# One-core cross-attention and FFN stack: first loads in order of need, and new instruction orders on all engines

## The chip, the cores and the metric

The kernel runs on one core of one Trainium2 chip. The metric is the device time of one execution in microseconds (us); the kernel before takes 190.49 us (median of 3 runs, 190.47 to 190.52). One further execution was profiled; it took 191.22 us itself, of which 189.4 us lie between its first and its last instruction (its span).

## What is computed

`x` is 16 x 256 tokens of 128 numbers (float32), `ctx` 16 x 64 keys of 128. Four layers follow each other, each reading a layer norm of `x` (without weights) and adding to `x`:

```python
# A: attention with a trilinear similarity
Sim = (xn @ w1)[:, :, None] + (ctx @ w2)[:, None, :] + einsum(xn * w3, ctx) + b_sim
hq  = softmax(Sim, axis=2) @ ctx
hc  = softmax(max(Sim, axis=2), axis=1) @ xn            # one vector for each batch
x   = x + concat([xn, hq, xn * hq, xn * hc]) @ W_qv + b_qv
# B: 64 units of 16 inner values each
s   = layernorm(x) @ Win + bin
x   = x + (einsum(relu(s[..., None] * W1 + b1), W2) + b2) @ Wout + bout
# C: plain attention, keys ctx @ WK.T, values ctx @ WV.T, queries layernorm(x) @ WQ.T
x   = x + softmax(q @ k.T / sqrt(128)) @ v
# D: ternary weights (sign and threshold at half the mean magnitude), 512 hidden
h   = gelu(layernorm(x) @ absmean(W_fc).T)
x   = x + (layernorm(h) * ln_w + ln_b) @ absmean(W_proj).T
```

## The kernel before

The 16 batches are taken as 8 groups of 2 (`g` = 0 to 7); a group is 512 tokens, held as four tiles of 128 x 128 in `X`. For each group the four layers A, B, C and D run as chains of small steps, and the groups overlap: while group 0 is in layer D, group 5 may be in layer B. Every step is a helper (`xT_A(g)`, `scores(...)`, `norm(...)`, `units(g, i)`) that waits on counting semaphores, issues a few instructions and increments a semaphore. Each engine executes its helpers strictly in the order in which they are written out by hand at the end of its block; there is no loop and no scheduler at run time. A step whose wait isn't met holds up all that is written behind it on that engine.

The five blocks and their lists:

- SyncE (SP, list from line 262) issues all large loads on one queue: `load_x(g)` (256 KB, one group of `x`), `load_keys_transposed(half)` (`cT`, 256 KB), `load_keys(half)` (`CTX`, 256 KB), `wqv` (256 KB), `pack1` (192 KB: weights of the keys, of the queries, and a bias), `pack2` (448 KB: values' weights, `Wout`, `Win` and more), `wfc` and `wpj` (256 KB each). After them it issues the stores.
- GpSimd (POOL, from line 343) makes constants, the inverse roots (`rstd`, two instructions each), normalises the softmax (`normalise`), adds biases (`add_bout`, `add_out_bias`) and part of the squares (`add_squares_23`).
- ScalarE (ACT, from line 537) loads `cols` on its own queue, then does exponentials, the 64 `units`, `gelu`, squares and most copies out of PSUM. `similarity_keys(half)` (line 437) scales `cT`; `keys_by_w2(half)` (line 453) copies the product of `cT` with `w2`; `evac_xT` (line 468) copies transposed tokens.
- VectorE (DVE, from line 971) does statistics (`stats`, `aggregate`), `norm` (line 782, four instructions a group), row maxima, the small steps of layer A's second softmax (`tile_max`, `tile_max_diagonal`, `batch_max`, `batch_shift`, `batch_sum`, `batch_scale`, `batch_mean`, `fold_mean`), `product`, the residual sums, `centre_query_weights` (line 886), `key_outputs` (line 881), and `square(0..1, c)` and `residual_out` of layer D.
- TensorE (PE, from line 1566) starts with `warm_up(6)`, products of ones that nobody reads; then `keys_times_w2(0)` (line 1452, waits for `cols` and `cT` half 0), `warm_up(4)`, `outputs_of_keys(0)` (line 1460, waits for `wqv`), `xT_A(0)` (line 1302, transposes the normalised tokens) and so on. A float32 product is two passes, so that 4 products show as 8 instructions.

For each group of layer A the work goes from engine to engine: `norm` (DVE), `xT_A` (PE), `evac_xT` (ACT), `scores` (PE, needs `simkey` from `similarity_keys`), `key_term` and `row_max_A` (DVE, needs `rkey` from `keys_by_w2`), `turn_max` (PE), `tile_max` and `tile_max_diagonal` (DVE), `spread_max` (PE), `batch_max` and `batch_shift` (DVE), `batch_exps` (ACT), `batch_sums` (PE). Near line 1720 the end of layers B and C of groups 6 and 7 meets the start of layer D: `up(1, 0)` (line 1528) waits for `residual_out(0, 0)` (DVE, line 968), `xT_C(7)` (line 1320) waits for `residual_C(6)` (DVE, line 871).

Of the kernel before, what the change touches and what calls it, by code (L numbers as in the profile page):

```python
# [20 lines left out]
def xattn_ffn_stack(nc, x, ctx_in, ctxT, cols_in, wqv_in, pack1_in, pack2_in, wfc_in, wpj_in, out):  # L21
# [4 lines left out]
    HC = HID // P  # L26
# [5 lines left out]
    with ExitStack() as es:  # L32
# [213 lines left out]
        def _(sp):  # L246
# [15 lines left out]
            load_x(1)  # L262
            load_x(0)
            load_keys_transposed(0)
            load_x(2)
            sp.dma_start(wqv[:, :, :], wqv_in.rearrange("p (k n) -> p k n", k=4)).then_inc(ld["wqv"], 16)
            load_keys_transposed(1)
            sp.dma_start(wfc[:, :], wfc_in).then_inc(ld["wfc"], 16)
            load_x(7)
            load_x(5)  # L270
            sp.dma_start(pack1[:, :], pack1_in).then_inc(ld["pack1"], 16)
            load_keys(1)
            load_x(4)
            load_x(3)
            load_keys(0)
            load_x(6)
            sp.dma_start(wpj[:, :, :], wpj_in.rearrange("p (c d) -> p c d", c=HC)).then_inc(ld["wpj"], 16)
            sp.dma_start(pack2[:, :], pack2_in).then_inc(ld["pack2"], 16)
# [5 lines left out]
        def _(pool):  # L284
# [63 lines left out]
            normalise(A, pA, rsA, aA, 1)  # L348
            rstd(B, nB, 0)
            rstd(A, nA, 3)  # L350
            normalise(A, pA, rsA, aA, 2)
            rstd(B, nB, 1)
            rstd(A, nA, 4)
            add_bout(0)
            rstd(A, nA, 5)
            add_bout(1)
            normalise(A, pA, rsA, aA, 3)
            rstd(B, nB, 2)
            add_bout(2)
            rstd(C, nC, 0)  # L360
            rstd(A, nA, 6)
            rstd(A, nA, 7)
            normalise(A, pA, rsA, aA, 4)
            rstd(B, nB, 3)
            normalise(C, pC, rsC, aC, 0)
            add_bout(3)
            weights_below(0)
            rstd(C, nC, 1)
            weights_below(1)
            normalise(A, pA, rsA, aA, 5)  # L370
            normalise(C, pC, rsC, aC, 1)
            rstd(Dd, nD, 0)
            rstd(B, nB, 4)
            add_bout(4)
            rstd(C, nC, 2)
            rstd(Dd, nD, 1)
            normalise(A, pA, rsA, aA, 6)
            rstd(B, nB, 5)
            normalise(C, pC, rsC, aC, 2)
            add_bout(5)  # L380
# [4 lines left out]
            rstd(Dd, nD, 2)  # L385
            rstd(C, nC, 4)
            add_bout(6)
# [17 lines left out]
            rstd(Dd, nD, 5)  # L405
# [3 lines left out]
            rstd(Dd, nD, 6)  # L409
# [3 lines left out]
            add_squares_23(4)  # L413
            add_out_bias(4)
            rstd_hidden(3)
            add_squares_23(5)
            rstd_hidden(4)
            add_out_bias(5)
            add_out_bias(6)
            rstd_hidden(5)  # L420
            add_squares_23(6)
# [6 lines left out]
        def _(act):  # L428
            def load_columns():
                act.dma_start(cols[:, :], cols_in).then_inc(ld["cols"], 16)  # L430
# [112 lines left out]
            evac_xT(A, xTA_ps(1), xTA, 1)  # L543
            exps_A(0)
# [4 lines left out]
            weight_sums()  # L549
            projected_keys(0)  # L550
            evac_aT(A, aTA_ps(1), aTA, 1)
            evac_xT(A, xTA_ps(2), xTA, 2)
            exps_A(2)
            evac_xT(B, xTB_ps, xTB, 0)
            key_values(0)
            projected_keys(1)
            batch_exps(2)
            evac_aT(A, aTA_ps(2), aTA, 2)
# [4 lines left out]
            evac_xT(A, xTA_ps(3), xTA, 3)  # L563
            units(0, 4)
            units(0, 5)
            units(0, 6)
            units(0, 7)
# [4 lines left out]
            batch_exps(3)  # L572
            units(1, 0)
            units(1, 1)
# [3 lines left out]
            evac_xT(A, xTA_ps(4), xTA, 4)  # L578
# [3 lines left out]
            evac_xT(C, xTC_ps, xTC, 0)  # L582
            units(1, 7)
            exps_A(4)
            evac_xT(B, xTB_ps, xTB, 2)
            exps_C(0)
            batch_exps(4)
            unit_sums(1)
            units(2, 0)
            evac_aT(A, aTA_ps(4), aTA, 4)  # L590
            units(2, 1)
# [5 lines left out]
            evac_xT(A, xTA_ps(5), xTA, 5)  # L597
# [3 lines left out]
            exps_A(5)  # L601
            evac_xT(B, xTB_ps, xTB, 3)
            unit_sums(2)
            exps_C(1)
            batch_exps(5)
            units(3, 0)
            units(3, 1)
            evac_aT(C, aTC_ps, aTC, 1)
            units(3, 2)
            evac_aT(A, aTA_ps(5), aTA, 5)  # L610
            units(3, 3)
            evac_xT(A, xTA_ps(6), xTA, 6)
            units(3, 4)
            units(3, 5)
            fold_norm_weight()
            evac_xT(C, xTC_ps, xTC, 2)
            units(3, 6)
            units(3, 7)
            exps_A(6)
            evac_xT(B, xTB_ps, xTB, 4)  # L620
            exps_C(2)
            batch_exps(6)
            unit_sums(3)
            units(4, 0)
            evac_aT(A, aTA_ps(6), aTA, 6)
            units(4, 1)
            units(4, 2)
            evac_aT(C, aTC_ps, aTC, 2)
            units(4, 3)
            evac_xT(A, xTA_ps(7), xTA, 7)  # L630
            units(4, 4)
            units(4, 5)
            units(4, 6)
            units(4, 7)
            evac_xT(C, xTC_ps, xTC, 3)
            exps_A(7)
            evac_xT(B, xTB_ps, xTB, 5)
            exps_C(3)
            unit_sums(4)
            units(5, 0)  # L640
            evac_aT(C, aTC_ps, aTC, 3)
            units(5, 1)
            batch_exps(7)
            units(5, 2)
            evac_aT(A, aTA_ps(7), aTA, 7)
            units(5, 3)
            units(5, 4)
            units(5, 5)
            evac_xT(C, xTC_ps, xTC, 4)
# [1196 lines left out]
```

## Time and profile before

| | us |
|---|---|
| median of 3 runs | 190.49 |
| the profiled execution itself | 191.22 |
| its span, first to last instruction | 189.4 |
| TensorE (PE) busy | 176.5 |
| VectorE (DVE) busy | 148.9 |
| ScalarE (ACT) busy | 140.8 |
| GpSimd (POOL) busy | 94.7 |

The profile names each instruction by engine, line of the kernel, operation and tiles. "Busy" sums instructions; matmuls are pipelined and their ends are modelled, so a busy PE is not PE at its peak. The granted TensorE clock is 2.4 GHz at share 1.00 and 1.2 GHz at half of it. A bracket behind a row of the timeline says how long the engine stood idle before it and who ended that.

### The profile page before, as it was taken

How to read it: one execution, taken by the hardware profiler on the slowest of the kernel's cores; microseconds unless marked ns; L12 is line 12 of the kernel's file. 1: busy time of each engine (PE TensorE's matmuls, PEld its weight loads, DVE VectorE, ACT ScalarE, POOL GpSimd, SP SyncE). 2: the span in 40 equal slices, each digit the busy share in tenths (PEclk: the TensorE clock that was granted, in tenths of full speed). 3: DMA queues.
4: the chain of work that ended last, by engine and by line, in shares of the span. 5: the costliest groups of instructions: out<-in, count | busy, mean ns of one | idle time of the engine just before them, and what ended most of it. 6: DMA issues, size and time to landing. Idle time of an engine off the chain costs nothing.

```text
span 189.4 us, 4373 instructions
## 1 busy us (share of the span) xinstructions
PE 176.5 (93%) x1378; PEld 136.3 (72%) x1378; DVE 148.9 (79%) x617; ACT 140.8 (74%) x343; POOL 94.7 (50%) x128
## 2 busy tenths in 40 slices
PE   6699999999999999999999999998889999999980
PEld 5488896876778768757957596594576877788870
DVE  0937999897996979987989759889886989685562
ACT  0535816867979798999789799999779979586700
POOL 2503124753566378364243705267654597458372
PEclk9999999999999999999999999999999999999997
DMA  5992000000000000000000000000100010111103
GB/s 166 333 382 93 3 0 0 5 0 2 3 0 2 0 3 2 2 3 0 0 5 0 0 3 2 0 0 5 55 0 0 3 55 3 59 55 59 41 15 111
DMA packets 5814, 6.97 MB, mean 37 GB/s; under 512 B 544, under 2 KB 4768, under 8 KB 5792
## 3 DMA queue, kind: packets, MB, share of 16 engines
q1 hardware_dynamic: 5648, 6.69, 10.4%
q8 instruction: 11, 0.18, 0.4%
q14 instruction: 11, 0.09, 0.2%
q10 hardware_dynamic: 144, 0.02, 0.1%
HBM read 4.60 MB, written 2.10 MB: 35 GB/s over the span
## 4 chain that ended last, share of the span: by engine, by line
PE 78%; DVE 8%; POOL 4%; issue 3%; DMA 2%; ACT 1%; POOLq 1%; SPq 0%; DVEq 0%; ACTq 0%
PE ps L1562 10%; PE ps L1414 8%; PE ps L1341 7%; PE ps L1425 7%; PE ps L1403 4%; PE ps L1432 4%; PE ps L1404 4%; PE ps L1377 4%; PE ps L1528 3%; PE ps L1529 3%; DMA cT<-in_ctxT 2%; PE ps L1444 2%; PE ps L1388 2%; PE ps L1311 2%; DVE xnD L782 2%
## 5 line engine op out<-in xcount | busy, mean ns | idle before, releaser
L505 ACT ACTIVATE u<-ps,b_s,cols 128x512 f32<-128x512 f32 x64 | 46.8, 796 | 3.3 <-PE ps L1414 3.3
L1562 PEld LDWEIGHTS ps<-wc,gel 128*128 128x128 f32 x256 | 32.2, 191 | 3.7 <-issue 1.1
L1562 PE MATMUL ps<-wc,gel 128*128 128x129 f32 x256 | 34.0, 276 | 0.0
L522 ACT ACTIVATE gel<-ps 128x512 f32<-128x512 f32 x32 | 18.9, 600 | 5.6 <-PE ps L1529 4.4
L1425 PE MATMUL ps<-u,pack 128*32 128x512 f32 x128 | 16.9, 605 | 0.0
L308 POOL TENSOR_TENSOR aA<-pA,rsA 128x256 f32<-128x256 f32 x8 | 4.9, 612 | 22.7 <-DVE rsA L812 22.7
L1414 PE MATMUL ps<-xTB,pack 128*128 128x512 f32 x32 | 15.8, 615 | 0.1
L475 ACT ACTIVATE pA<-simA,mxA 128x64 f32<-128x64 f32 x32 | 10.7, 337 | 5.5 <-DVE mxA L796 5.5
L527 ACT ACTIVATE sq<-gel 128x512 f32<-128x512 f32 x24 | 14.5, 633 | 0.2
L335 POOL TENSOR_TENSOR sq<-sq 128x512 f32<-128x512 f32 x8 | 10.5, 1316 | 8.0 <-ACT sq L527 4.6
L1528 PE MATMUL ps<-hiD,wfc_q 128*128 128x512 f16 x32 | 12.2, 381 | 1.4 <-DVE X L968 1.4
L485 ACT ACTIVATE pC<-ps,shC,rstdC 128x64 f32<-128x64 f32 x32 | 12.5, 405 | 0.4 <-DVE shC L807 0.3
L1403 PE MATMUL ps<-w,xTA 128*128 128x128 f32 x64 | 12.5, 278 | 0.2 <-DVE w L850 0.2
L317 POOL TENSOR_TENSOR xb<-X,bout 128x512 f32<-128x512 f32 x8 | 10.3, 1291 | 4.7 <-DVE X L867 4.7
L330 POOL TENSOR_TENSOR rsE<-vc,neg_half 128x4 f32<-128x4 f32 x8 | 9.3, 1168 | 6.2 <-DVE vc L962 6.2
L1404 PE MATMUL ps<-wqv,prodT 128*128 128x128 f32 x64 | 12.4, 275 | 0.0
L325 POOL TENSOR_TENSOR xe<-X,out_bias 128x512 f32<-128x512 f32 x8 | 11.1, 1389 | 2.5 <-DVE X L968 2.5
L1529 PE MATMUL ps<-loD,wfc_q 128*128 128x512 f16 x32 | 12.1, 379 | 0.0
L968 DVE SCALAR_TENSOR_TENSOR X<-ps,rsE,xe 128x128 f32<-128x128 f32 x32 | 9.4, 341 | 3.3 <-POOL rsE L330 3.3
L782 DVE TENSOR_SCALAR xnD<-X,mvD,rstdD 128x128 f32<-128x128 f32 x32 | 10.9, 402 | 0.0
L1414 PEld LDWEIGHTS ps<-xTB,pack 128*128 128x128 f32 x32 | 5.4, 190 | 7.5 <-issue 5.0
L782 DVE TENSOR_SCALAR xnB<-X,mvB,rstdB 128x128 f32<-128x128 f32 x32 | 10.0, 376 | 0.9 <-POOL rstdB L303 0.9
(154 smaller groups left out, 466.0 us busy)
## 6 DMA issues: line engine op xcount, KB each, us to landing
X<-in_x SPq DMA_DIRECT2D x8, 256.0 KB, 5.6
out<-X SPq DMA_DIRECT2D x8, 256.0 KB, 2.1
cT<-in_ctxT SPq DMA_DIRECT2D x2, 256.0 KB, 4.8
CTX<-in_ctx SPq DMA_DIRECT2D x2, 256.0 KB, 5.9
pack<-in_pack SPq DMA_DIRECT2D x1, 448.0 KB, 6.9
wqv<-in_wqv SPq DMA_DIRECT2D x1, 256.0 KB, 4.9
wfc<-in_wfc SPq DMA_DIRECT2D x1, 256.0 KB, 5.2
wpj<-in_wpj SPq DMA_DIRECT2D x1, 256.0 KB, 6.4
```

What stands on the lines that cost most here:

```text
L505: act.activation(u[:, c, :], s_ps[be], ACT.Relu, bias=b1_s[:, c:c + 1], scale=col(C_U1 + c)).then_inc(B["u"], 1)
L522: act.activation(gel[g % 2][:, c, :], bank((KP, KQ)[c % 2]), ACT.Gelu).then_inc(Dd["gel"], 1)
L527: act.activation(sq[g % 2][:, c, :], gel[g % 2][:, c, :], ACT.Square).then_inc(Dd["sqA"], 1)
L782: last = dve.tensor_scalar(xn[g % 2][:, k * P:(k + 1) * P], xtile(g, k), n["mv"][:, g, k, 0:1], n["rstd"][:, g, k:k + 1], ALU.subtract, AL ...
L1341: last = pe.matmul(dst[:, t * P + b * SK:t * P + (b + 1) * SK], xt[g % 2][:, k * P:(k + 1) * P], keys[:, g * P + b * SK:g * P + (b + 1) * SK],
L1403: pe.matmul(o, xTA[g % 2][:, k * P:(k + 1) * P], w14[g % 2][:, b, :], start=False, stop=False, skip_group_check=True)
L1404: last = pe.matmul(o, prodT[g % 2][:, k * P:(k + 1) * P], wqv[:, 2, :], start=False, stop=True, skip_group_check=True)
L1414: last = pe.matmul(s_ps[be], win[:, be, :], xTB[g % 2][:, :], start=True, stop=True, skip_group_check=True)
L1425: last = pe.matmul(g_ps[32 * i:32 * i + 32, :], usum[:, 4 * be + j, :], u[:, 4 * be + j, :], start=r == 0, stop=r == 1, skip_group_check=True)
L1528: pe.matmul(o, wfc_q[:, c * P:(c + 1) * P], hiD[g % 2][:, :], start=True, stop=False, skip_group_check=True)
L1529: pe.matmul(o, wfc_q[:, c * P:(c + 1) * P], loD[g % 2][:, :], start=False, stop=True, skip_group_check=True).then_inc(Dd["fc_mm"], 1)
L1562: last = pe.matmul(o_pair[pair_of(g)][:, k // 2, k % 2, :], gel[g % 2][:, c, k * P:(k + 1) * P], wc[:, c, :], start=c == 0, stop=c == HC - ...
```

## The change

No instruction, wait, tile or size is changed; every list has the same steps as before, in another order. The loads on SP:

```diff
-            load_x(1)
             load_x(0)
             load_keys_transposed(0)
+            sp.dma_start(wqv[:, :, :], ...).then_inc(ld["wqv"], 16)
+            load_x(1)
+            sp.dma_start(pack1[:, :], pack1_in).then_inc(ld["pack1"], 16)
+            load_keys(0)
+            load_keys_transposed(1)
+            sp.dma_start(pack2[:, :], pack2_in).then_inc(ld["pack2"], 16)
             load_x(2)
-            sp.dma_start(wqv[:, :, :], ...).then_inc(ld["wqv"], 16)
-            load_keys_transposed(1)
+            load_x(3)
+            load_keys(1)
             sp.dma_start(wfc[:, :], wfc_in).then_inc(ld["wfc"], 16)
+            sp.dma_start(wpj[:, :, :], ...).then_inc(ld["wpj"], 16)
+            load_x(4)
+            load_x(5)
+            load_x(6)
             load_x(7)
...
```

The starts of the lists of ACT, DVE and PE:

```diff
             load_columns()
+            keys_by_w2(0)
             similarity_keys(0)
-            similarity_keys(1)
             evac_xT(A, xTA_ps(0), xTA, 0)
-            keys_by_w2(0)
+            exps_A(0)
+            evac_xT(A, xTA_ps(1), xTA, 1)
             keys_by_w2(1)
...
+            unit_biases()
             stats(A, nA, 0)
-            unit_biases()
             aggregate(A, nA, 0)
+            norm(A, nA, xnA, 0)
             stats(A, nA, 1)
+            centre_query_weights()
             aggregate(A, nA, 1)
-            norm(A, nA, xnA, 0)
-            stats(A, nA, 2)
-            norm(A, nA, xnA, 1)
             key_outputs(0)
             key_term(0)
             row_max_A(0)
+            norm(A, nA, xnA, 1)
             tile_max(0)
+            stats(A, nA, 2)
+            row_scale(A, smA, rsA, 0)
             tile_max_diagonal(0)
+            key_outputs(1)
             batch_max(0)
...
             outputs_of_keys(0)
+            weights_of_keys()
             xT_A(0)
+            scores(A, xTA, simkey, scA(0), 0)
+            project_keys(0)
+            outputs_of_keys(1)
+            turn_max(0)
+            xT_A(1)
             keys_times_w2(1)
-            scores(A, xTA, simkey, scA(0), 0)
-            xT_A(1)
-            weights_of_keys()
-            turn_max(0)
-            outputs_of_keys(1)
             spread_max(0)
             scores(A, xTA, simkey, scA(1), 1)
...
```

The lists are rearranged in this way all along, up to about step `norm(Dd, 7)` of the last group. Around the start of layer D, on DVE and on POOL:

```diff
             square_sums(0)
             residual_C(5)
-            stats(C, nC, 6)
             token_square_sums(0)
-            aggregate(C, nC, 6)
+            norm(Dd, nD, xnD, 3)
+            hidden_var(0)
             stats(Dd, nD, 5)
-            hidden_var(0)
-            aggregate(Dd, nD, 5)
             hidden_var_eps(0)
             row_max_C(6)
             row_shift_C(6)
-            norm(Dd, nD, xnD, 3)
             residual_out(0, 0)
-            row_scale(C, smC, rsC, 6)
+            norm(Dd, nD, xnD, 4)
             low_half(2)
             residual_out(0, 1)
+            row_scale(C, smC, rsC, 6)
+            aggregate(Dd, nD, 5)
             residual_B(7)
...
+            add_bout(7)
+            add_out_bias(0)
             rstd(C, nC, 5)
             add_squares_23(0)
             normalise(C, pC, rsC, aC, 5)
             rstd(Dd, nD, 4)
-            add_out_bias(0)
+            add_out_bias(1)
             rstd(C, nC, 6)
             rstd_hidden(0)
-            add_bout(7)
             normalise(C, pC, rsC, aC, 6)
-            add_out_bias(1)
-            add_out_bias(2)
+            rstd(Dd, nD, 5)
             rstd(C, nC, 7)
             add_squares_23(1)
             normalise(C, pC, rsC, aC, 7)
-            rstd(Dd, nD, 5)
+            add_out_bias(2)
...
```

On DVE `square_sums(3)` now stands ahead of the last normalisation, `norm(Dd, 7)`, and `square_sums(4)` behind it:

```diff
+            norm(Dd, nD, xnD, 6)
             low_half(5)
             residual_out(2, 0)
+            square_sums(3)
+            residual_out(2, 1)
             add_squares_01(4)
-            norm(Dd, nD, xnD, 6)
-            square_sums(3)
             token_square_sums(3)
-            residual_out(2, 1)
+            add_squares(4)
+            norm(Dd, nD, xnD, 7)
             hidden_var(3)
-            add_squares(4)
+            hidden_var_eps(3)
+            square_sums(4)
             low_half(6)
...
```

## Rows read from the trace of the kernel before

**Rows 1.** The page's first part: busy us of each engine, share, instructions.
```profile
PE 176.5 (93%) x1378; PEld 136.3 (72%) x1378; DVE 148.9 (79%) x617; ACT 140.8 (74%) x343; POOL 94.7 (50%) x128
```

**Rows 2.** Busy time by window: stretch, length, engines' busy us, clock, DMA, GB/s.
```profile
10.00:15.00 5.00, 5.00 (x29) 4.28 (x28) 1.22 (x3) 1.75 (x3) 0.00 (x0) 1.00 1.07 385
...
20.00:25.00 5.00, 5.00 (x47) 4.67 (x46) 4.80 (x23) 3.12 (x13) 0.61 (x1) 1.00 0.01 3
```

**Rows 3.** Timeline of SP's queue, the first issues: start, us, line.
```profile
0.72 0.95 SPq L248 DMA_DIRECT2D X<-in_x  x2
1.72 0.46 SPq L256 DMA_DIRECT2D cT<-in_ctxT  x1
```

**Rows 4.** DMA issues of 0.6:1.1 and of 1.7:2.1: size, us to landing.
```profile
X<-in_x SPq DMA_DIRECT2D x1, 256.0 KB, 3.0
...
cT<-in_ctxT SPq DMA_DIRECT2D x1, 256.0 KB, 4.6
```

**Rows 5.** Timeline of PE and ACT from 0 to 17: start, us, engine, line.
```profile
1.79 2.93 PE L1495 MATMUL ps<-ones 128*128 128x128 f32 x12 [1.79 <-POOL m4d L293]
...
6.35 1.28 ACT L437 ACT_TABLE_LOAD   x1 [6.35 <-DMA cT<-in_ctxT]
...
6.41 2.04 PE L1452 MATMUL ps<-cT,cols 128*128 128x512 f32 x2 [1.69 <-DMA cT<-in_ctxT]
...
7.64 1.52 ACT L437 ACTIVATE simkey<-cT,cols 128x512 f32<-128x512 f32 x2
...
9.95 1.91 PE L1460 MATMUL ps<-wqv,cT 128*128 128x128 f32 x8
...
12.51 1.07 PE L1452 MATMUL ps<-cT,cols 128*128 128x512 f32 x2
12.76 0.60 ACT L468 ACTIVATE xTA<-ps 128x512 f32<-128x512 f32 x1 [3.60 <-PE ps L1302]
13.25 1.26 ACT L453 ACTIVATE rkey<-ps,cols 128x512 f32<-128x512 f32 x2
...
13.50 1.08 PE L1341 MATMUL ps<-simkey,xTA 128*128 128x64 f32 x8
...
15.62 0.27 PE L1365 MATMUL ps<-ident,mxA 128*4 128x128 f32 x1 [0.37 <-DVE mxA L796]
...
15.73 1.06 PE L1460 MATMUL ps<-wqv,cT 128*128 128x128 f32 x8
```

**Rows 6.** Timeline of DVE from 8 to 11.
```profile
8.33 0.86 DVE L770 BATCH_NORM_STATS2 statsA<-X 128x6 f32<-128x128 f32 x4
9.11 1.10 DVE L782 TENSOR_SCALAR xnA<-X,mvA,rstdA 128x128 f32<-128x128 f32 x4
```

**Rows 7.** Timelines of DVE, POOL and PE where layer D begins.
```profile
130.47 2.07 DVE L782 TENSOR_SCALAR xnD<-X,mvD,rstdD 128x128 f32<-128x128 f32 x4
...
130.82 1.39 POOL L317 TENSOR_TENSOR xb<-X,bout 128x512 f32<-128x512 f32 x1
...
133.21 0.38 PE L1528 MATMUL ps<-hiD,wfc_q 128*128 128x512 f16 x1 [1.45 <-DVE X L968]
...
133.80 2.50 POOL L325 TENSOR_TENSOR xe<-X,out_bias 128x512 f32<-128x512 f32 x2
...
135.34 1.50 DVE L932 TENSOR_TENSOR sq<-gel 128x512 f32<-128x512 f32 x1
...
138.36 0.63 PE L1320 MATMUL ps<-ident,X 128*128 128x128 f32 x4 [0.86 <-DVE X L871]
```

**Rows 8.** The same, where `square_sums(3)` comes.
```profile
159.03 2.13 DVE L782 TENSOR_SCALAR xnD<-X,mvD,rstdD 128x128 f32<-128x128 f32 x4
...
161.41 0.33 PE L1545 MATMUL ps<-ident,ssb 128*128 128x128 f32 x1 [0.64 <-DVE ssb L948]
```

**Rows 9.** Timeline of PE, its last instruction.
```profile
183.61 0.33 PE L1545 MATMUL ps<-ident,ssb 128*128 128x128 f32 x1
```

**Rows 10.** Line 782's instructions: min/median/max ns of one.
```profile
L782 DVE TENSOR_SCALAR xnD<-X,mvD,rstdD x32: 330/341/1357, 92.9 to 165.9; 128x128 f32<-128x128 f32 x32
```

More of the change, by code:

```diff
@@ L566, in _ @@
             units(0, 6)
+            batch_exps(3)
             units(0, 7)
@@ L577, in _ @@
             units(1, 3)
-            evac_xT(A, xTA_ps(4), xTA, 4)
+            evac_xT(C, xTC_ps, xTC, 0)
             units(1, 4)
@@ L1030, in _ @@
             batch_mean(2)
+            stats(A, nA, 4)
+            stats(B, nB, 1)
+            fold_mean(2)
+            aggregate(A, nA, 4)
+            aggregate(B, nB, 1)
+            stats(A, nA, 5)
+            key_term(3)
+            row_max_A(3)
+            aggregate(A, nA, 5)
+            product(2)
             norm(B, nB, xnB, 1)
-            stats(A, nA, 5)
-            product(2)
-            aggregate(A, nA, 5)
-            fold_mean(2)
+            tile_max(3)
+            unit_bias_output()
@@ L1083, in _ @@
-            weight_scales()
-            aggregate(C, nC, 1)
-            product(4)
             key_term(5)
             row_max_A(5)
+            aggregate(C, nC, 1)
+            residual_C(0)
+            product(4)
+            tile_max(5)
             stats(Dd, nD, 0)
-            quantise(0)
+            norm(A, nA, xnA, 6)
+            tile_max_diagonal(5)
+            norm(B, nB, xnB, 3)
             row_max_C(1)
-            tile_max(5)
             row_shift_C(1)
-            row_scale(A, smA, rsA, 5)
@@ L1579, in _ @@
             batch_sums(0)
-            aT(A, aA, aTA_ps(0), 0)
             turn_max(1)
-            project_keys(0)
+            attended(0)
             spread_max(1)
-            attended(0)
+            project_keys(1)
+            outA(0)
+            aT(A, aA, aTA_ps(1), 1)
+            xT_A(2)
             batch_sums(1)
-            aT(A, aA, aTA_ps(1), 1)
-            outA(0)
-            xT_A(2)
+            scores(A, xTA, simkey, scA(2), 2)
             attended(1)
-            scores(A, xTA, simkey, scA(2), 2)
+            turn_max(2)
@@ L1591, in _ @@
             values_of_keys(0)
+            spread_max(2)
             outA(1)
-            turn_max(2)
-            project_keys(1)
+            batch_sums(2)
             xT_B(0)
-            spread_max(2)
+            aT(A, aA, aTA_ps(2), 2)
             unit_bias_through_output()
-            aT(A, aA, aTA_ps(2), 2)
+            xT_A(3)
             inner(0)
-            batch_sums(2)
+            scores(A, xTA, simkey, scA(3), 3)
             attended(2)
-            xT_A(3)
             values_of_keys(1)
+            turn_max(3)
@@ L1604, in _ @@
+            outA(2)
+            spread_max(3)
             sum_units(0, 0)
-            scores(A, xTA, simkey, scA(3), 3)
-            outA(2)
-            turn_max(3)
+            batch_sums(3)
             xT_B(1)
             sum_units(0, 1)
-            spread_max(3)
             inner(1)
-            batch_sums(3)
+            xT_A(4)
+            outB(0)
             aT(A, aA, aTA_ps(3), 3)
-            outB(0)
-            xT_A(4)
+            scores(A, xTA, simkey, scA(4), 4)
+            xT_C(0)
@@ L1616, in _ @@
             attended(3)
             sum_units(1, 0)
-            xT_C(0)
-            scores(A, xTA, simkey, scA(4), 4)
-            outA(3)
             turn_max(4)
             scores(C, xTC, projkey, scC, 0)
+            spread_max(4)
+            outA(3)
             xT_B(2)
             sum_units(1, 1)
-            spread_max(4)
+            batch_sums(4)
             inner(2)
-            aT(A, aA, aTA_ps(4), 4)
+            xT_A(5)
             outB(1)
             aT(C, aC, aTC_ps, 0)
-            batch_sums(4)
+            aT(A, aA, aTA_ps(4), 4)
@@ L1631, in _ @@
+            scores(A, xTA, simkey, scA(5), 5)
             outC(0)
             attended(4)
+            sum_units(2, 0)
+            turn_max(5)
             xT_C(1)
-            xT_A(5)
-            sum_units(2, 0)
+            outA(4)
+            scores(C, xTC, projkey, scC, 1)
+            spread_max(5)
             sum_partitions()
-            scores(A, xTA, simkey, scA(5), 5)
-            scores(C, xTC, projkey, scC, 1)
             sum_units(2, 1)
             xT_B(3)
-            turn_max(5)
@@ L1642, in _ @@
-            outA(4)
-            spread_max(5)
+            batch_sums(5)
             inner(3)
-            batch_sums(5)
-            aT(C, aC, aTC_ps, 1)
-            outB(2)
             aT(A, aA, aTA_ps(5), 5)
             xT_A(6)
+            outB(2)
+            aT(C, aC, aTC_ps, 1)
+            scores(A, xTA, simkey, scA(6), 6)
             outC(1)
@@ L1652, in _ @@
             sum_units(3, 0)
-            scores(A, xTA, simkey, scA(6), 6)
+            turn_max(6)
             xT_C(2)
             outA(5)
-            turn_max(6)
+            spread_max(6)
             scores(C, xTC, projkey, scC, 2)
-            spread_max(6)
             xT_B(4)
```

472 lines of the change are left out of this document (224 added, 248 removed).

## The prediction, as it went on record

> **What bounds the kernel now.** I read the busy shares first: TensorE is busy 176.5 of 189.4 us [rows 1], all others are well below. So I looked for the 12.9 us in which it is not: 6.41 us before its first product that is of use, less 2.93 us of warm-up that lies in there, then nothing but small gaps until 131.8, then gaps of 1.45, 0.86 and 0.64 us [rows 7, 8], and 5.5 us of tail from 183.9 to 189.4 behind its last matmul [rows 9]. By windows it has no gap at all from 20 to 25, with VectorE at 4.80 of 5 beside it [rows 2]: the two are nearly equally full in the early part. The set of instructions is fixed by the change, so PE's work is fixed. The time can only move through (a) when the first product starts, (b) how long PE runs at the low clock, (c) gaps in PE's list, (d) the tail.
>
> **The start of PE.** `keys_times_w2(0)` starts at 6.41, released by `cT` [rows 5]. `cT` half 0 is SP's third issue, at 1.72, and takes 4.6 us; the first issue, a group of `x` of the same 256 KB at 0.72, takes 3.0 [rows 3, 4]. In the changed list `x` 0 is first and `cT` half 0 second, issued at about 1.2. Best, it takes what the first issue took and lands at 1.2 + 3.1 = 4.3; worst, it keeps its own 4.6 and lands at 5.8. I take 4.4, as a place in the queue nearer to the first one; then PE is free of warm-up only at 1.79 + 2.93 = 4.7 [rows 5], and the product starts at about 4.6. That is 1.8 us earlier; with the worst end it is 0.5.
>
> A rule of the Trainium skill bears on this ("DMA: Bandwidth & Descriptors", Why a DMA increments its semaphore by 16): a transfer runs on up to 16 DMA engines that finish independently, and the waiter needs all of them. By it a late landing belongs to whichever engine was slow at that moment, so the lag would fall on the third issue, now `wqv`. By that rule the term is 1.8, and if the lag belongs to `cT` it is 0.5; the rows of before can't tell the two apart.
>
> **The other loads.** From 10 to 15 us they come in at 385 GB/s [rows 2], 0.68 us for 256 KB. By it, and with the one lag before it, `wqv` (third) lands at 6.3 and is needed about 3.5 us after the first product begins, at 8; `x` 1 (fourth) at 7, `pack1` at 7.6, needed by `weights_of_keys` at 9; `CTX` 0 at 8.3, `cT` half 1 at 9, needed at 12; `x` 2 (ninth, behind 448 KB of `pack2`) at 10.6, needed by VectorE at about 13.7. The rest is in by 16 as before, and its users come after 20. Each of these costs nothing while that cover stands; `x` 2 has the least that matters, 3 us, and if it were 3 us later every us more would hold up VectorE's whole list.
>
> **The low clock.** The granted clock is listed at 1.00 throughout [rows 2], but the same four products of `cT` and `wqv` take 1.91 us at 9.95 and 1.06 at 15.73 [rows 5]: PE ran at 1.2 GHz then and at 2.4 GHz from about 12.6, where `keys_times_w2(1)` takes 1.07 against 2.04 for the other half. So 6.2 us, from 6.41 to 12.6, ran at half speed, which costs 3.1. In the changed kernel the warm-up's end (4.7) and the first product (4.6) touch, where a gap of 1.69 lay [rows 5]. If the clock rises as long after the first product as before, the cost stays 3.1: term 0. If it rises as long after the start of the warm-up as it did behind the first product (1.79 + 6.2 = 8.0), 3.4 us run low and cost 1.7: term -1.4. A loss is as far away: a gap that I find below comes near 10 us, and if it kept the clock low as the gap of 1.69 may have, the cost would be up to 1.4 more. I take -1.0, nearer to the joined case, as nothing then separates the two runs.
>
> The skill states it so ("TensorE: Matmul & The Clock Gate", What's actually happening): the throttled state is the default and activity releases it. By it the joined activity gives the -1.4; the row with the gap agrees that the warm-up alone did not do it.
>
> **New gaps in PE's list at the start.** Walking the new lists by durations of before:
> - ACT's first step is now `keys_by_w2(0)`, which waits for the product. Its table load (1.28, in rows 5 right behind `cT`) moves behind that wait: 4.6 + 2.04 = 6.6, table to 7.9, `rkey` (1.26 / 2) to 8.6, `simkey(0)` (1.52 / 2) to 9.3. Before, `simkey` was ready at 9.16 and used at 13.50. It is still ready before `xTA(0)`.
> - PE: `warm_up(4)` and `outputs_of_keys(0)` (the same eight instructions of 128 x 128, 1.91 at the low clock, of which 0.2 overlap what follows) bring it to 9.2 or 10, `weights_of_keys` and `xT_A(0)` to about 10.2. `scores(0)` stands right behind `xT_A(0)` and must wait for the copy `evac_xT(0)` (0.60) and its hand-overs: a gap of 0.75. Before, `keys_times_w2(1)` (1.07) covered it [rows 5].
> - DVE: `norm(1)` (1.10), and `stats(2)` (0.86) [rows 6] now stand between `row_max_A(0)` and `tile_max_diagonal(0)`, the chain that `xT_A(1)` and `spread_max(0)` wait for: PE has `project_keys(0)` and `outputs_of_keys(1)` (1.0 each) in front of it, and I find gaps of 0.3 and 0.3. Further on `product(0)` stands late for `outA(0)` (0.25), and `fold_mean(1)`, `tile_max(2)`, `product(1)` ahead of `tile_max_diagonal(2)` (0.85). Sum 2.45, less the one gap of 0.37 that before has there [rows 5]: +2.1. Bounds: 0.4 (only the first is real) to 3.0.
>
> Start in all: -1.8 - 1.0 + 2.1 = -0.7.
>
> **The middle, 30 to 125.** PE has no gap there before, so a new order can only keep that or lose. VectorE's idle of early (1.22 busy of 5 from 10 to 15 [rows 2]) is now filled with `norm(1)` and `stats(2)`, so it enters the stretch about 2 us ahead and is less likely to hold PE. I take +0.1, bounds 0 to 1.5.
>
> **The start of layer D.** PE waits 1.45 at 133.21 for `residual_out(0, 0)`, which stood behind `norm(Dd, 3)`. This took 2.07, with POOL's `xb` beside it from 130.82 [rows 7], where the four take 1.10 undisturbed [rows 6, 10]. In the new list `norm(Dd, 3)` is ahead of `hidden_var(0)`, and `residual_out(0, 0)` waits for `rsE` from POOL instead; both would be ready at about 131.7: the gap of 1.45 goes. But `norm(Dd, 4)` now stands between the two halves of `residual_out(0)`, and `up(1, 1)` waits for the second: I find a gap of 0.5 there, and ScalarE's table load for `gelu(1, 0)` ends no earlier than before, so that some 0.4 to 0.7 of the gain is lost again. The second gap (0.86 at 138.36) waits for `residual_C(6)`, behind a `square` of 1.50 beside POOL's two `xe` (2.50) [rows 7]; other squares take 0.68. With `add_out_bias(1)` moved ahead and `(2)` back, this square has no POOL beside it: -0.8, of which PE sees 0.4. I take -1.0 for both, bounds -2.3 (both gone) and +0.5 (`norm(Dd, 4)` at 2.1 us in its new place).
>
> The skill names the mechanism ("SBUF — State Buffer", shared port pair): VectorE in a two-port mode and GpSimd lock each other out for whole instructions. The rows agree: single instructions of line 782 reach 1.357 us where the median is 0.341 [rows 10].
>
> **The end.** PE waits 0.64 for `ssb` behind a `norm` of 2.13 [rows 8]. `square_sums(3)` is now ahead of `norm(Dd, 7)`, but `square_sums(4)` behind it: -0.2, bounds -0.6 to +0.6. The tail has the same steps: 0.
>
> **Sum.** -0.7 + 0.1 - 1.0 - 0.2 = -1.8. The profiled execution took 191.22, so it would take 189.4; the median of the runs is 0.73 below it, which gives 190.49 - 1.8 = 188.7.
>
> **Rivals.**
> 1. Larger gain: clock up at 8.0 and of the start's gaps only the 0.75: -1.8 - 1.4 + 0.4 = -2.8, with -0.7 later: 187.0. For it: VectorE is ahead there. Against: each gap came from a list where DVE's steps stand in the way.
> 2. The loads were hidden anyway: PE's earlier start is given back to the early chain through VectorE (gaps 3.0, no clock term: +1.2), and layer D gains 1.0: 190.6, no change. For it: VectorE is at 4.80 of 5 from 20 to 25.
> 3. Slower: the lag belongs to `cT`. It lands at 5.8, and a gap of 1.2 behind the warm-up remains, so the clock term is 0. The table load behind the product then puts `simkey` at 10.7 and, with PE's list at the low clock, `xTA` at 13.3: `scores(0)` starts at 13.45, as before (13.50 [rows 5]), but with `keys_times_w2(1)` (0.86) still to do. That and the later gaps (1.7 less 0.37) make +2.2 at the start, less 0.2 for `weights_of_keys` already done; D and the end give back 1.0 as in the forecast's lower half: +1.0, 191.5. It decides once the landing is later than about 5.2: then the clock term and the first gain no longer pay for the gaps. That the middle alone loses more than 1.8 has the same sign.
>
> **Chances.** Forecast and its near values 0.46, rival 1 0.18, rival 2 0.16, rival 3 and its like 0.20. A measurement can tell 0.2%, 0.38 us, from no change. Faster 0.67, same 0.11 (most of rival 2), slower 0.22. The range 186.9 to 191.3 takes in all but the far ends of rivals 1 and 3; the forecast's own is 187.6 to 189.9.
>
> **What would show it.** The first `keys_times_w2` row at 4.6 and released by nothing but the warm-up; the products of line 1460 at 9.95 against 15.73: whether the first of them is short now; a gap before the first row of line 1341; gaps before lines 1369 and 1403 until 30; no gap of 1.45 before line 1528 near 131; the `square` of line 932 at 0.68. It is wrong if PE's first product starts after 5.5, if PE shows gaps between 40 and 120, or if the clock rises as late as 12.6.

## The result, and the profile after

The changed kernel takes 185.95 us (median of 4 runs, 185.74 to 186.22) against 190.50 (4 runs, 190.47 to 191.58): ratio 0.9748, 95% interval 0.9711 to 0.9785, 4.55 us faster. Forecast were 188.7 and a range down to 186.9: the direction was right, the gain was two and a half times the forecast and lies outside the range. The intervals of the ratios, here and below, use only the fast runs of each kernel, those within 1.5% of its fastest, so a ratio need not equal that of the medians, which are of all runs. The four runs of before here are all at 190.47 or above; over 13 runs on another chip its median is 190.16 and the gain 4.4 (experiment 2). The profiled execution took 185.85 us with a span of 184.0, against 191.22 and 189.4.

The page of the changed kernel, first part, answers to [rows 1]:

```profile
PE 174.1 (95%) x1378; PEld 134.9 (73%) x1378; DVE 146.3 (80%) x617; ACT 140.7 (76%) x343; POOL 93.8 (51%) x128
```

PE has the same 1378 instructions and yet is busy 2.4 us less. The tail is as long as before: 5.45 us behind the last matmul, which now ends at 178.55. So the 5.4 us of span split into 1.7 us less idle in front of the first product, 2.4 us less busy time, and 1.3 us less of gaps. The timeline of PE (and the steps of ACT and DVE beside it) at the start shows the first two, against [rows 5]:

```profile
1.79 2.93 PE L1495 MATMUL ps<-ones 128*128 128x128 f32 x12 [1.79 <-POOL m4d L293]
4.51 1.92 PE L1452 MATMUL ps<-cT,cols 128*128 128x512 f32 x2
6.22 1.21 PE L1495 MATMUL ps<-ones 128*128 128x128 f32 x8
7.27 1.06 PE L1460 MATMUL ps<-wqv,cT 128*128 128x128 f32 x8
...
8.38 0.60 PE L1302 MATMUL ps<-ident,xnA 128*128 128x128 f32 x4
9.83 1.08 PE L1341 MATMUL ps<-simkey,xTA 128*128 128x64 f32 x8 [0.85 <-ACT xTA L468]
```

The first product starts at 4.51 with no wait in front of it. It is still long (1.92), but the eight warm-up instructions behind it take 1.21 where they took 1.91, and the four products of line 1460 take 1.06 where they took 1.91: the clock went from 1.2 to 2.4 GHz at about 6.5 instead of 12.6. The only gap in these rows is the forecast one before `scores(0)`.

The landings, of the issues of 1.15:1.6 and 1.7:2.1, against [rows 4]:

```profile
cT<-in_ctxT SPq DMA_DIRECT2D x1, 256.0 KB, 3.0
...
wqv<-in_wqv SPq DMA_DIRECT2D x1, 256.0 KB, 4.9
```

`cT` as second issue takes 3.0 us, and it is `wqv`, now third, that takes 4.9. The issues behind the third are as long in both traces (4.7 to 5.2 for the next two of 256 KB). The late part of PE, all its marked gaps from 110 on, against [rows 7, 8]:

```profile
125.59 1.10 PE L1341 MATMUL ps<-projkey,xTC 128*128 128x64 f32 x8 [0.25 <-ACT xTC L468]
129.60 1.16 PE L1432 MATMUL ps<-pack,accB 128*128 128x128 f32 x8 [0.51 <-ACT accB L510]
138.58 0.43 PE L1539 MATMUL ps<-sq,ones 128*32 128x128 f32 x8 [0.25 <-DVE sq L943]
```

Gaps of 1.45, 0.86 and 0.64 are gone; those of 0.25 before line 1341 and 0.51 before line 1432 are new, both waits for ScalarE. On DVE the steps that had stood beside POOL's sums now run undisturbed:

```profile
127.30 0.61 DVE L968 SCALAR_TENSOR_TENSOR X<-ps,rsE,xe 128x128 f32<-128x128 f32 x2
127.82 1.11 DVE L782 TENSOR_SCALAR xnD<-X,mvD,rstdD 128x128 f32<-128x128 f32 x4
...
131.49 0.69 DVE L932 TENSOR_TENSOR sq<-gel 128x512 f32<-128x512 f32 x1
```

### The profile page after: what moved, and what is told of

It is laid out like the page before. It is cut to its first block, busy times and chain, and to the rows that moved or that the text cites. A ratio compares the mean times of both kernels' runs of the same rounds, so it can differ in the third digit from the quotient of the medians.

```text
span 184.0 us, 4373 instructions
## 1 busy us (share of the span) xinstructions
PE 174.1 (95%) x1378; PEld 134.9 (73%) x1378; DVE 146.3 (80%) x617; ACT 140.7 (76%) x343; POOL 93.8 (51%) x128
## 4 chain that ended last, share of the span: by engine, by line
PE 81%; DVE 6%; POOL 4%; issue 4%; ACT 3%; POOLq 1%; DVEq 0%; ACTq 0%
PE ps L1562 11%; PE ps L1414 8%; PE ps L1425 8%; PE ps L1341 7%; PE ps L1432 4%; PE ps L1403 4%; PE ps L1404 4%; PE ps L1377 4%; PE ps L1528 3%; PE ps L1529 3%; PE ps L1311 2%; PE ps L1444 2%; PE ps L1388 2%; PE ps L1320 2%; PE ps L1302 2%
## 5 line engine op out<-in xcount | busy, mean ns | idle before, releaser
L527 ACT ACTIVATE sq<-gel 128x512 f32<-128x512 f32 x24 | 15.0, 642 | 0.8 <-PE ps L1539 0.6
L1403 PE MATMUL ps<-w,xTA 128*128 128x128 f32 x64 | 12.6, 278 | 0.0
L325 POOL TENSOR_TENSOR xe<-X,out_bias 128x512 f32<-128x512 f32 x8 | 10.2, 1272 | 1.5 <-DVE X L968 1.5
L301 POOL TENSOR_TENSOR veC<-mvC,eps 128x4 f32<-128x4 f32 x8 | 2.5, 316 | 16.4 <-DVE mvC L775 16.4
L782 DVE TENSOR_SCALAR xnA<-X,mvA,rstdA 128x128 f32<-128x128 f32 x32 | 9.7, 366 | 1.4 <-POOL rstdA L303 1.4
L1403 PEld LDWEIGHTS ps<-w,xTA 128*128 128x128 f32 x64 | 9.9, 192 | 1.0 <-issue 0.7
L308 POOL TENSOR_TENSOR aC<-pC,rsC 128x256 f32<-128x256 f32 x8 | 5.0, 624 | 10.2 <-DVE rsC L812 10.1
```

Of the source, the lines that this page charges most:

```text
L527: act.activation(sq[g % 2][:, c, :], gel[g % 2][:, c, :], ACT.Square).then_inc(Dd["sqA"], 1)
L1403: pe.matmul(o, xTA[g % 2][:, k * P:(k + 1) * P], w14[g % 2][:, b, :], start=False, stop=False, skip_group_check=True)
```

## Experiments

**1. Each half alone, and early and late part alone.** Theory: most of the gain is the start (first product, clock), the rest the late gaps. Rival: the lists are what gains, the loads do little. All four are put together from whole lists or parts of them, all ten runs of each beside 31 runs of before on the same chip (median 189.9).

```diff
 # c1: SP's new list; GpSimd, ScalarE, VectorE, TensorE as before
 # c2: SP's list as before; the other four new
```

> SP's list of the changed kernel with the lists of before on all other engines. Start theory (the gain is the earlier first product and the earlier rise of TensorE's clock): the first product starts near 4.5 instead of 6.41, the clock is up near 6.5, and the time falls by 2 to 3.5 us against before (188.5 to 187); it is short of the whole 4.5 because stats(2) and stats of x 1 stand where x 2 and x 1 now land later. Orders theory (the new lists close gaps, the loads alone do little): within 1 us of before, since VectorE's old list is held by x 1 and x 2.

> SP's list of before with the new lists on all other engines. Start theory: first product at 6.4 as in before, clock up late, and key_outputs(0) and the two attended steps now wait for pack1 (10.9) and CTX half 0 (13.8): 190 to 192, little or no gain. Orders theory: 187 to 188.5, since the gaps at layer D still close.

Measured: c1 189.81 (ratio 1.0019, 0.9984 to 1.0053), c2 189.06 (1.0000, 0.9962 to 1.0038). Neither half has a gain that stands clear of the spread. c1 misses what the start theory expected, 2 to 3.5 us, and is where the rival had it, with the rival's reason (VectorE's old list is held by `x` 1 and `x` 2). Its first product does start at 4.64 and its products of line 1460 take 1.06 at 7.01, so the earlier start and clock that were expected of the loads are there. PE and DVE of c1, timeline from 4 to 13:

```profile
9.40 0.66 PE L1302 MATMUL ps<-ident,xnA 128*128 128x128 f32 x4 [1.33 <-DVE xnA L782]
...
12.54 0.66 PE L1302 MATMUL ps<-ident,xnA 128*128 128x128 f32 x4 [0.62 <-DVE xnA L782]
...
6.95 0.87 DVE L770 BATCH_NORM_STATS2 statsA<-X 128x6 f32<-128x128 f32 x4 [1.83 <-DMA X<-in_x]
...
10.59 0.87 DVE L770 BATCH_NORM_STATS2 statsA<-X 128x6 f32<-128x128 f32 x4 [1.25 <-DMA X<-in_x]
```

VectorE's old list takes statistics of group 1 before it normalises group 0, and those of group 2 before it normalises group 1. It stands 1.83 and 1.25 us before `x` 1 and `x` 2, and PE waits 1.33 and 0.62 for `xnA`. The loads' gain is there and is handed back by an in-order list that asks for what is now loaded late. c2 has the small late gaps of the new lists, but its first product waits for `cT` until 6.47 and its products of line 1460 still take 1.92 at 10.01. It is faster than the start theory had it (190 to 192) and slower than the rival (187 to 188.5).

```diff
 # c3: new loads, new lists up to batch_exps(3) / batch_mean(3) / batch_sums(3), before's after it
 # c4: before's loads and lists up to units(6, 4) / product(7) / outA(7), the new ones after it
```

> New loads and new lists up to batch_exps(3), batch_mean(3) and batch_sums(3), the lists of before from there on. Start theory: keeps 3 to 3.5 of the 4.5 us (187 to 187.5), with the old gaps of 1.45, 0.86 and 0.64 back. Orders theory: keeps at most 2 us.

> Everything of before up to outA(7), product of group 7 and units(6, 4), the new lists from there on. Start theory: the gaps of 1.45, 0.86 and 0.64 shrink to 1.2 in sum, as in the changed kernel, so -1.0 to -1.8 us (188.7 to 189.5). Orders theory: -2.5 us or more. If the early lists are what makes the late ones work: no gain.

Measured: c3 188.38 (187.83 to 189.07; ratio 0.9961, 0.9919 to 1.0003), c4 189.82 (187.54 to 190.63; 0.9997, 0.9946 to 1.0048). c3 is 1.5 us below before where the start theory expected 3 to 3.5; the rival, at most 2, is met, and the old late gaps are back as expected (1.59, 0.86 and 0.64). c4 gains nearly nothing where 1.0 to 1.8 were expected, which reads like its third case, that the late lists work only with the early ones. Part of c4 is its seam: PE, start and late gaps of c4:

```profile
6.11 2.05 PE L1452 MATMUL ps<-cT,cols 128*128 128x512 f32 x2 [1.39 <-DMA cT<-in_ctxT]
...
9.66 1.43 PE L1460 MATMUL ps<-wqv,cT 128*128 128x128 f32 x8
...
110.02 1.13 PE L1506 MATMUL ps<-wpj_v,ones 128*128 128x128 f32 x8 [0.88 <-DVE X L862]
...
129.23 0.99 PE L1341 MATMUL ps<-projkey,xTC 128*128 128x64 f32 x7 [0.25 <-ACT xTC L468]
```

0.88 us of wait for `residual_A(7)` is where the old list is joined to the new one. By its trace the late lists do close the late gaps with the old early lists in front of them, from 3.2 to 1.0 us without the seam. The other part, as far as is known, is the yardstick: the 31 runs of before lie in three groups, around 188.1 (7 runs), 189.5 to 190.7 (18) and 191.0 to 191.5 (6), and those of c4 as well (2, 6, 2). Against a kernel that jumps by 1 to 2 us from run to run, a part of 1 us can't be read off a median. That asked for the clock itself. Why the trace's 1.3 us do not show in c4's median was not settled.

**2. The clock.** Theory: before's groups are by when TensorE's clock rises; the changed kernel joins its warm-up to the first product and always gets an early rise. Rival: the change is worth the same whatever the clock does.

> The changed kernel once more, beside the others on one chip. Clock theory (before has several times, by when TensorE's clock rises; the changed kernel joins its warm-up to the first product and so always gets an early rise): all its runs lie within 0.6 us of each other, 185.7 to 186.3, while those of before spread over 187.9 to 191.5. Structure theory (the change is worth 4.5 us whatever the clock does): both spread alike.

Measured: 185.79, 4 runs from 185.70 to 186.13, beside 13 runs of before from 187.78 to 191.47 (median 190.16) on the same chip. The ratio is 0.9806 (0.9739 to 0.9872). The spread is 0.43 against 3.7 us, of 4 runs against 13.

```diff
-            warm_up(6)
+            warm_up(9)      # in the kernel before; nothing else
```

> The kernel before with warm_up(9) in place of warm_up(6): 18 instructions in place of 12, so the warm-up ends near 6.2, where the first product waits for cT at 6.3. Nothing else differs. Clock theory: the clock is up before or soon after 6.4 in every run, no product that is of use runs long at 1.2 GHz, and all runs are at the lowest times of before, 187.8 to 188.3. Structure theory: as before, 189.9 with the same spread.

Measured: 188.59, ten runs: eight from 188.10 to 188.72, one 189.12, one 190.66; ratio to the same 13 runs of before 0.9973 (0.9925 to 1.0021), medians 1.57 us apart. The interval takes in no change, so the time alone does not decide; eight of ten runs lie below 188.8, against four of before's thirteen. PE of c5:

```profile
1.79 3.83 PE L1495 MATMUL ps<-ones 128*128 128x128 f32 x18 [1.79 <-POOL m4d L293]
6.96 1.10 PE L1452 MATMUL ps<-cT,cols 128*128 128x512 f32 x2 [1.33 <-DMA cT<-in_ctxT]
7.89 1.05 PE L1495 MATMUL ps<-ones 128*128 128x128 f32 x8
...
11.05 1.08 PE L1341 MATMUL ps<-simkey,xTA 128*128 128x64 f32 x8
```

The eighteen warm-up instructions take 3.83, less than half as much again as the twelve (2.93): the last ones run at 2.4 GHz, and the first product takes 1.10 where [rows 5] have 2.04. Three more products of ones (six instructions), idle time before, bring nine of ten runs to 189.12 or less, eight of them into before's lowest group and its edge. The one at 190.66 has no trace; the theory says every run, so it isn't quite right. The warm-up ended at 5.62 and not at 6.2, and a gap of 1.33 us is still there. So this gap, behind the rise of the clock, did no harm; before's, of 1.69, came ahead of it.

The trace shows one thing more. `cT` landed later here: the first product starts at 6.96, where it starts at 6.41 in before's trace, 6.47 in c2's and 6.11 in c4's, all with the same first loads. So `cT` too moves the old kernel from run to run, by up to 0.85 us; with the new loads the first product starts between 4.37 and 4.65 in all ten traces. Line 1341 starts at 11.05, 2.45 us ahead of before's 13.50, although its first product is 0.55 later: the clock gave 3.0, the landing took back 0.55, and the two executions are 2.50 apart (188.72 against 191.22).

```diff
-            warm_up(6)
+            warm_up(3)      # in the changed kernel; nothing else
```

> The changed kernel with warm_up(3) in place of warm_up(6): the warm-up ends near 3.3 and 1.0 us is idle before the first product at 4.3. Clock theory: the clock rises later in some or all runs, by up to 3.4 us, which adds 0.5 to 1.7 us (186.5 to 187.7) and spreads the runs. Structure theory: the product starts 0.2 us earlier, time 185.7 to 186.0, no spread.

Measured: 187.36 (186.97 to 187.96), 1.57 us more than the changed kernel beside it. PE of c6:

```profile
1.79 1.65 PE L1495 MATMUL ps<-ones 128*128 128x128 f32 x6 [1.79 <-POOL m4d L293]
4.37 2.04 PE L1452 MATMUL ps<-cT,cols 128*128 128x512 f32 x2 [0.92 <-DMA cT<-in_ctxT]
6.20 1.91 PE L1495 MATMUL ps<-ones 128*128 128x128 f32 x8
7.91 1.71 PE L1460 MATMUL ps<-wqv,cT 128*128 128x128 f32 x8
9.46 0.39 PE L1466 MATMUL ps<-pack 128*128 128x128 f32 x2
```

The first product starts 0.14 earlier than in the changed kernel and PE is 1.3 us later by line 1466 (1.0 against the trace taken beside it, which has 8.46): it runs at the low clock until after 9, since line 1460 still takes 1.71 and line 1466 0.39 as ever. Both expectations of the clock theory are met, in size too; the rival's are not. This is what the change had in it besides its order: an early `cT` closes the 1.69 us between warm-up and work.

The other traces agree. Where a warm-up of twelve instructions touches the first product (the changed kernel twice, c1, c3, c8 and the four runs d1 to d4 below), the first products of line 1460 take 1.05 to 1.16. Where a gap lies between them (before, c2, c4, c6), they take 1.91, 1.92, 1.43 and 1.71. It is not shown that before's three groups are its clock rises: no run of its lowest group has a trace, c4 (189.50) is the nearest to its middle one, and c2, with before's loads and a gap of 1.74, has ten runs within 1.06 us. Nor does a joined warm-up always make runs alike: the ten of d1 lie within 0.43, those of c3 and d2 within 1.24 and 1.26. The rise of the clock and the landing of `cT` are the two causes that traces show.

**3. The late part, measured on a base that does not jump.**

```diff
 # d1: the changed kernel with before's lists from outA(7) / product(7) / units(6, 4) on
```

> The changed kernel with the lists of before from outA(7), product of group 7, units(6, 4) and norm(B, 7)'s inverse root on: the change without its late part. Its clock rises early as in the changed kernel, so the runs are close together. Late-gaps theory: the gaps of 1.45, 0.86, 0.64 and 0.27 come back where the changed kernel has 0.25, 0.51 and 0.25: +2.2 us (188.0). Rival, that the late gaps are the early lists' doing (groups arrive in another order of time): +0.5 or less.

Measured: 188.74, ten runs from 188.54 to 188.97. Against the changed kernel's 185.79 (another chip; before's medians on the two are 190.16 and 190.17) that is +2.9, more than the +2.2 expected. PE of d1:

```profile
130.65 0.38 PE L1528 MATMUL ps<-hiD,wfc_q 128*128 128x512 f16 x1 [1.45 <-DVE X L968]
135.80 0.63 PE L1320 MATMUL ps<-ident,X 128*128 128x128 f32 x4 [0.86 <-DVE X L871]
140.69 0.43 PE L1539 MATMUL ps<-sq,ones 128*32 128x128 f32 x8 [0.26 <-DVE sq L943]
158.84 0.33 PE L1545 MATMUL ps<-ident,ssb 128*128 128x128 f32 x1 [0.64 <-DVE ssb L948]
```

The four old gaps are back to the hundredth, though everything ahead of them comes from the new lists and 2.6 us earlier. They belong to the late lists alone. Of the 2.9, 2.2 are these gaps and 0.35 is a wait at d1's own seam (`accB`, line 1432 at 107.75).

d1 is also a second cut of the start alone: it is 1.4 us below before's median, as c3 was 1.5. So of the 4.4 us between the medians the early part (loads, first product, clock, new gaps) has 1.4 to 1.8 and the late lists 2.5 to 2.9, as the seam is counted. The theory of experiment 1, that most of the gain is the start, does not hold for the medians.

```diff
 # d2: the changed kernel with before's GpSimd list alone from its 49th step on
-            add_bout(7)
-            add_out_bias(0)
             rstd(C, nC, 5)
...
             normalise(C, pC, rsC, aC, 6)
+            add_out_bias(1)
+            add_out_bias(2)
...
```

> The changed kernel with only GpSimd's list of before from the 49th step on (both xe sums, add_out_bias(1) and (2), back to back beside square(1, 0)). Port theory: the square or a normalisation near 131 takes 1.5 to 2 us instead of 0.68 or 1.11, and PE shows a gap of 0.5 to 0.9 before xT_C(7): +0.5 to +1.0 us. Rival, that VectorE's own order closed the gap: under +0.3.

Measured: 189.70 (ten runs, 189.01 to 190.27), +3.9, far above both. DVE, POOL and PE of d2:

```profile
131.47 1.32 DVE L932 TENSOR_TENSOR sq<-gel 128x512 f32<-128x512 f32 x1
...
130.97 2.95 POOL L325 TENSOR_TENSOR xe<-X,out_bias 128x512 f32<-128x512 f32 x2
...
134.32 0.63 PE L1320 MATMUL ps<-ident,X 128*128 128x128 f32 x4 [0.60 <-DVE X L871]
...
156.90 1.72 POOL L325 TENSOR_TENSOR xe<-X,out_bias 128x512 f32<-128x512 f32 x1
...
157.53 1.65 DVE L943 TENSOR_TENSOR sq<-sq 128x512 f32<-128x512 f32 x1
...
159.23 0.42 PE L1539 MATMUL ps<-sq,ones 128*32 128x128 f32 x8 [0.75 <-DVE sq L943]
...
175.57 0.69 DVE L943 TENSOR_TENSOR sq<-sq 128x512 f32<-128x512 f32 x1 [2.45 <-POOL sq L335]
...
176.32 0.42 PE L1539 MATMUL ps<-sq,ones 128*32 128x128 f32 x8 [1.22 <-DVE sq L943]
```

The mechanism is as expected: with two `xe` sums beside it the square takes 1.32 instead of 0.69 (1.5 to 2 was expected), and `xT_C(7)` waits 0.60, which is the size given. The rest is further down and was not in the expectation. The wait of 0.75 is contention again: VectorE's sum of squares takes 1.65 beside GpSimd's `xe` of 1.72. That of 1.22 is order: VectorE stands 2.45 us for GpSimd's `add_squares_23` (line 335), which the old list brings too late for VectorE's new one. It costs more to leave one list of five behind (3.9) than all (2.9).

```diff
             token_square_sums(0)
-            norm(Dd, nD, xnD, 3)
             hidden_var(0)
...
             row_shift_C(6)
+            norm(Dd, nD, xnD, 3)
             residual_out(0, 0)
```

> The changed kernel with one VectorE step moved back: norm(Dd, 3) between row_shift_C(6) and residual_out(0, 0), as before. Order theory: residual_out(0, 0) comes 1.1 us later, near 129.0, and up(1, 0), now at 128.5 without a wait, waits 0.5 to 1.0: +0.5 to +1.0 us. Rival, that ScalarE's table load for gelu(1, 0) sets the pace there whatever VectorE does: +0.2 or less.

Measured: 186.80 (4 runs, 186.46 to 187.27), +1.0: the upper end of the order theory. PE of d3:

```profile
129.52 0.38 PE L1528 MATMUL ps<-hiD,wfc_q 128*128 128x512 f16 x1 [0.52 <-DVE X L968]
...
130.04 1.16 PE L1432 MATMUL ps<-pack,accB 128*128 128x128 f32 x8
131.66 0.38 PE L1528 MATMUL ps<-hiD,wfc_q 128*128 128x512 f16 x1 [0.46 <-DVE X L968]
```

One normalisation of 1.1 us in front of `residual_out(0, 0)` makes PE wait 0.98 for its two halves, and spares it the 0.51 before line 1432, whose `accB` is now there in time. So 0.47 of the +1.0 is the order's, still above the rival's 0.2. Another 0.22 was there before: `scores(0)` starts at 10.28 in this trace and at 10.06 in the changed kernel's second one. The remaining 0.2 between those two traces (187.03 against 186.13) is not accounted for.

**4. Further.**

```diff
+            similarity_keys(0)     # ScalarE, the changed kernel
             keys_by_w2(0)
-            similarity_keys(0)
...
             keys_times_w2(0)       # TensorE
-            warm_up(4)
             outputs_of_keys(0)
```

> The changed kernel with similarity_keys(0) ahead of keys_by_w2(0) on ScalarE, so that the table load runs at 4.3 instead of 6.5, and without warm_up(4). Expected by both theories: the gap of 0.85 before scores(0) shrinks to 0.6 and outputs_of_keys(0) starts at 6.7 (wqv) instead of 7.3: -0.4 to -0.8 us if the clock still rises near 6.5 (185.2 to 185.5). Clock theory adds: with 0.5 us idle at 6.3 it may rise later, which costs up to 1.5.

Measured: 185.12, 4 runs from 185.03 to 185.43, every one below every run of the changed kernel beside it (185.79); ratio to before 0.977 (0.9704 to 0.9836). It is faster than both, by 0.67 us over the changed kernel. PE and ACT of c8:

```profile
4.65 1.79 PE L1452 MATMUL ps<-cT,cols 128*128 128x512 f32 x2
6.27 1.05 PE L1460 MATMUL ps<-wqv,cT 128*128 128x128 f32 x8
...
9.10 1.08 PE L1341 MATMUL ps<-simkey,xTA 128*128 128x64 f32 x8 [0.78 <-ACT xTA L468]
...
4.58 1.28 ACT L437 ACT_TABLE_LOAD   x1 [4.58 <-DMA cT<-in_ctxT]
```

The table load moved from 6.51 to 4.58, `scores(0)` starts at 9.10 instead of 9.83 (10.06 in the trace taken beside it). The gap before it is 0.78 in that trace as well, so the gap did not shrink; everything ahead of it moved, with line 1460 at 6.27 instead of 7.27 and 7.56. The two edits were not tried one by one.

```diff
-            load_keys(0)
             load_keys_transposed(1)
+            load_keys(0)
...
             xT_A(0)
+            keys_times_w2(1)
             scores(A, xTA, simkey, scA(0), 0)    # on top of c8
```

> The version of similarity_keys(0) first and no warm_up(4), and beyond it cT half 1 loaded ahead of CTX half 0, and keys_times_w2(1) between xT_A(0) and scores(0), where PE waits 0.78 us for the copy. If cT half 1 lands by 8.4: the gap of 0.78 is covered, -0.5 to -0.8 us against that version (184.3 to 184.6). If it lands at 8.9 or VectorE's chain is what counts next: within 0.2 us of it (185.1).

Measured: 187.37, ten runs: four from 185.30 to 185.63 and six from 187.24 to 189.33. Neither branch of the expectation. In the profiled run (187.51) the gap before `scores(0)` is covered, and then the clock falls. Windows of d4, PE's busy time and the granted clock:

```profile
10.00:17.00 7.00, 6.31 (x49) 1.00 0.84 300
17.00:20.40 3.40, 3.40 (x16) 0.50 0.01 2
20.40:24.00 3.60, 3.60 (x32) 1.00 0.02 5
```

From 17 to 20.4 it is at 1.2 GHz with PE fully busy, which costs 1.7. The other five long runs have no trace. Before it PE had waited 0.45 for `wqv` and 0.15 and 0.54 for VectorE. Which of these matters was not tried; also its good runs are no better than c8's.

## Why the prediction was right or wrong

- **First product.** Forecast -1.8 by a start at 4.6 and a landing at 4.4; measured 4.51, -1.9. The choice between the rates was right: the lag left `cT` (3.0) and is now `wqv`'s (4.9). It is not one issue's, though: the issues behind the third are as long. The Trainium skill ("DMA: Bandwidth & Descriptors", Why a DMA increments its semaphore by 16) has a transfer run on up to 16 DMA engines that finish independently. No row here shows single engines; that the lag would pass to the third issue was the prediction's own inference, and the landings of 3.0 and 4.9 bear it out.
- **The low clock: mis-sized.** Forecast -1.0 between -1.4 and +1.4, with the joined case at a rise near 8.0. It rose at 6.5. From first product to rise it was 6.2 us before and 2.0 now, so 3.1 - 1.0 = -2.1, outside the bounds. The step that failed is the best case, built from how long it had taken behind the first product in one execution; c4's trace, with the same warm-up and a gap of 1.39, has the first products of line 1460 at 1.43 where that one has 1.91. The direction is shown by experiment 2: c6's four runs all lie above the changed kernel's (medians 1.57 apart), and c5's trace is 3.0 us quicker from first product to line 1341. The Trainium skill ("TensorE: Matmul & The Clock Gate", What's actually happening) has activity release the throttle. The traces agree: six more warm-up instructions bring the first product from 2.04 to 1.10.
- **New gaps at the start: mis-sized.** Forecast +2.1 between 0.4 and 3.0; from 5 to 30 us PE now stands 1.3 where it stood 0.4: +1.0. The gap before `scores(0)` was forecast at 0.75 and is 0.85. Of the four after it the two small ones (0.3 + 0.3) are 0.15 in sum, that of 0.25 before `outA(0)` isn't there, and that of 0.85 before `spread_max(2)` is 0.22. Each was a wait at the end of a long chain added up; VectorE's steps came earlier than my sum.
- **The other loads.** Hidden, as said, under the new lists. Under the old ones they are not: c1 shows 1.83 and 1.25 us of wait for `x`.
- **The middle.** Forecast +0.1 with nothing to gain, as the prediction read no gap there. From 60 to 120 PE has no gap in either kernel, but from 30 to 60 it had 0.30 us of them before and has 0.06 now: -0.2.
- **Start of layer D and end: mis-sized.** Forecast -1.2 in sum, of which -1.0 is layer D. PE's gaps from 120 on fall from 3.3 to 1.2: -2.0, and undoing this part costs 2.9. Three steps of the sum failed. The gap of 0.86 was counted at 0.4 and went altogether. The gap of 0.5 for the second half of `residual_out` did not come: the 0.51 that stands there is another, for `accB`, and that the sizes agree is luck. ScalarE does give back 0.76 (0.51 and 0.25), near the 0.4 to 0.7 forecast, but through two copies and not through `gelu`'s table load; it was counted on top of the gap that did not come. At the end -0.2 was forecast, and the wait of 0.64 went altogether. The contention of VectorE and GpSimd held (2.07 and 1.50 became 1.11 and 0.69; 1.32 and 1.65 in d2). The Trainium skill ("SBUF — State Buffer", Terms, shared port pair) describes an exclusive lock of the two engines' common ports for a whole instruction. The trace agrees: one instruction of line 782 takes 1.357 where the median is 0.341 [rows 10].
- **From one execution to the median.** I carried over 0.73 us by which before's profiled execution lay above its median. That execution has the clock's rise at 12.6 and lies in before's upper group, so the clock is the likely cause; the median runs of before have no trace. The changed kernel's profiled execution is 0.1 below its median, so of the 5.4 us between the two executions 4.55 are left between the medians.

The steps that failed are thus three terms of the sum (the low clock, the new gaps at the start, the late gaps), each too small a gain or too large a loss by about 1 us, and all to one side. Rival 1 named the right mechanisms for the start (-2.8; -3.0 in the traces), and was still short, as it had only -0.7 for all that comes later. Rivals 2 and 3 did not occur. On the medians the early part is worth 1.4 to 1.8 against 0.7 forecast and the late one 2.5 to 2.9 against 1.2, so the late part was under-rated most.

## What to carry to other kernels

- Let the warm-up of TensorE either reach its first real product or be long enough that the clock is up before it stops. Here a gap of 0.92 us cost 1.57 between medians (c6), and three more products of ones in idle time brought one execution 2.5 us below another and the median 1.57 lower (c5).
- Order of loads and order of steps are one change. Loads alone gained nothing against before's median because one in-order engine asked for the old sequence, and leaving one engine's late list behind cost more (3.9) than leaving all of them (2.9).
- Before weighing parts of a change, look whether the base has several times; measure the parts by undoing them on the version that does not jump.

## What was not expected of the hardware

- The same program, before, takes 187.8 to 191.5 us from run to run, in groups 1 to 2 us apart. In its trace with the rise at 12.6 the low clock cost 3.1 us; between two traces with the same first loads (before and c5) it was worth 3.0.
- Of the loads on SP's queue the first two take 2.8 to 3.3 us, the third 4.0 to 5.3 and those behind it no less, whichever data they carry (before, after, c1, c4, c5, c8 and d4). The third's own time differs from run to run: 4.3, 4.6 and 5.1 for `cT` with the old loads.
- The granted clock fell for 3.4 us in the middle of work in one execution (d4, 17 to 20.4), with PE 6.31 of 7 us busy ahead of it.
